# A recommender tower's last tile: products through DRAM member by member, and a layer moved behind the last sums

## What was changed

The last tile's products get a DRAM tensor of their own, with the member as its first dimension. An own row is then one run of 27 x 32 values (3,456 bytes) in SBUF and in DRAM; before, it was 27 runs of 32 values (128 bytes) in DRAM. The wrapped rows of all four members are issued by POOL, behind its gathers. The read back is one transfer for each part and member, 117 runs of 128 bytes, where it was one for each part, 117 runs of 512 bytes; SyncE issues those of members 0 and 1, ScalarE those of members 2 and 3. The semaphore counts follow. In the schedule, tile 14's second layer (`two`) goes behind the last sums.

```diff
     one, two, three = layers(LAST_Q)
     out += layers(LAST_Q - 1)[2] + [("pairs", LAST_Q, k) for k in range(PAIR_TILES)] + one
-    out += [("dense",)] + two
+    out.append(("dense",))
 
     for k in range(PAIR_TILES):
         out += [("pairs", LAST_Q + 1, k), ("sums", k)]
-    return out + three + sum(layers(LAST_Q + 1)[1:], [])
+    return out + two + three + sum(layers(LAST_Q + 1)[1:], [])
...
-    last_scratch = nc.dram_tensor("last_scratch", [2, FEATURES + SHIFTS, FEATURES, MEMBERS, GROUPS], F32).ap()
+    last_scratch = nc.dram_tensor("last_scratch", [FEATURES + SHIFTS, FEATURES, MEMBERS, GROUPS], F32).ap()
+
+    by_member = nc.dram_tensor("by_member", [MEMBERS, FEATURES + SHIFTS, FEATURES, GROUPS], F32).ap()
...
         def write_last(engine, members):
             engine.wait_ge(gram_taken, GRAM_BATCHES * TILES)
             for s in members:
-                write_own(engine, last_gram[1], last_scratch[1], s, own_out)
-            for s in members:
-                write_wrapped(engine, last_gram[1], last_scratch[1], s, wrapped_out)
-
-        def read_last(engine, k):
+                engine.dma_start(by_member[s, 0:FEATURES],
+                                 last_gram[1][first_row(s):first_row(s) + STRIP_COLS:IN_STRIP, s % IN_STRIP]
+                                 ).then_inc(own_out, 16)
+
+        def write_last_wrapped(engine):
+            engine.wait_ge(gram_taken, GRAM_BATCHES * TILES)
+            for s in range(MEMBERS):
+                engine.dma_start(by_member[s, FEATURES:, WRAP_F:],
+                                 last_gram[1][first_row(s):first_row(s) + IN_STRIP * SHIFTS:IN_STRIP, s % IN_STRIP, WRAP_F:]
+                                 ).then_inc(wrapped_out, 16)
+
+        def read_last(engine, members):
+            row = FEATURES * GROUPS
             engine.wait_ge(own_out, 16 * MEMBERS)
-            if k > 0:
-                engine.wait_ge(wrapped_out, 16 * MEMBERS)
-
-            engine.wait_ge(pairs_in[k], 16 * CHUNKS)
-            read_part(engine, last_scratch[1], GROUPS, TILE, k)
+            for k in range(PAIR_TILES):
+                if k == 1:
+                    engine.wait_ge(wrapped_out, 16 * MEMBERS)
+
+                engine.wait_ge(pairs_in[k], 16 * CHUNKS)
+                for s in members:
+                    first = by_member[s, 1 + PAIR_F * k, PAIR_F * k, :]
+                    src = bass.AP(tensor=first.tensor, offset=first.offset,
+                                  ap=[[row, SHIFTS], [row + GROUPS, PAIR_F], [1, GROUPS]])
+                    col = TILE + s * GROUPS
+                    engine.dma_start(raw_pairs[:, k, col:col + GROUPS], src).then_inc(pairs_in[k], 16)
...
             write_last(sp, range(2))
-            read_last(sp, 0)
-            read_last(sp, 2)
+            read_last(sp, range(2))
...
                         ).then_inc(gathered[n % ROW_SLOTS], 16)
+            write_last_wrapped(pool)
...
                 elif kind == "dense":
-                    read_last(act, 1)
+                    read_last(act, range(2, MEMBERS))
...
-                dve.wait_ge(pairs_in[k], 16 * (q + 1))
+                dve.wait_ge(pairs_in[k], 16 * (CHUNKS + (MEMBERS if q > LAST_Q else 0)) if q >= LAST_Q else 16 * (q + 1))
```

More of the change, by code:

```diff
@@ L363, in bounce_tile @@
                 for s in range(MEMBERS):
-                    write_own(sp, last_gram[0], last_scratch[0], s, scratch_out)
-                    write_wrapped(sp, last_gram[0], last_scratch[0], s, scratch_out)
+                    write_own(sp, last_gram[0], last_scratch, s, scratch_out)
+                    write_wrapped(sp, last_gram[0], last_scratch, s, scratch_out)
                 sp.wait_ge(mlp_ready, ACCS * (LAST_Q - 1) + H1_TILES)
@@ L369, in bounce_tile @@
                 for k in range(PAIR_TILES):
-                    read_part(sp, last_scratch[0], GROUPS, 0, k)
+                    read_part(sp, last_scratch, GROUPS, 0, k)
             def store(q):
```

## The computation

```python
e = jnp.stack([tbl_0[ids[:, 0]], ..., tbl_25[ids[:, 25]]], axis=1)
combined = jnp.concatenate([dense[:, None, :], e], axis=1)           # 2048 x 27 x 128
interactions = jnp.einsum('bfd,bgd->bfg', combined, combined)
z = jnp.concatenate([dense, interactions[:, _IU0, _IU1]], axis=1)    # 351 pairs
h = jnp.concatenate([z, dense], axis=1)
h = jnp.maximum(h @ W_top1 + b_top1, 0.0)    # 607 -> 512
h = jnp.maximum(h @ W_top2 + b_top2, 0.0)    # 512 -> 256
y = h @ W_top3                               # 256 -> 1
```

## Baseline

| | us |
|---|---|
| median of three runs (383.25 to 383.43) | 383.25 |
| the profiled execution | 384.75 |
| its span in the trace | 382.9 |
| TensorE busy (PE) | 347.1 (91%) |
| VectorE busy (DVE) | 235.6 (62%) |
| ScalarE busy (ACT) | 136.0 (36%) |
| GpSimd busy (POOL) | 265.9 (69%) |

### Its profile

The page is one execution under the profiler, slowest core; times in us unless marked ns, Lnnn a source line. Parts: engine busy times, 40 slices in busy tenths (PEclk is TensorE's granted clock), DMA queues, the critical chain, the costliest instruction groups (busy, mean ns, idle before and its releaser), DMA issues.

```text
span 382.9 us, 9759 instructions
## 1 busy us (share of the span) xinstructions
PE 347.1 (91%) x4144; PEld 321.6 (84%) x4144; DVE 235.6 (62%) x432; ACT 136.0 (36%) x302; POOL 265.9 (69%) x276
## 2 busy tenths in 40 slices
PE   0468866998999999999999999999999999999897
PEld 0467866997998899989998999979987999888786
DVE  2589974694855868477745876586745775530231
ACT  2334230432334332524252334433343334344301
POOL 6788776777777777777777777777777777775000
PEclk9989996999999999999999999999999999999996
DMA  7779553495838682569467443759287332645220
GB/s 179 252 294 250 154 98 91 64 179 138 116 73 170 145 116 56 132 145 119 102 81 196 117 104 72 157 156 118 56 111 172 112 103 63 145 111 116 42 43 0
DMA packets 63365, 47.35 MB, mean 124 GB/s; under 512 B 41733, under 2 KB 57317, under 8 KB 63322
## 3 DMA queue, kind: packets, MB, share of 16 engines
q1 hardware_dynamic: 52360, 28.52, 38.4%
q0 software_dynamic: 8704, 17.84, 17.1%
q10 hardware_dynamic: 2258, 0.37, 0.6%
HBM read 39.33 MB, written 7.36 MB: 122 GB/s over the span
## 4 chain that ended last, share of the span: by engine, by line
PE 54%; POOL 17%; DMA 9%; issue 9%; SPq 5%; DVE 3%; ACT 3%
PE turn_ps L483 23%; POOL rows L436 17%; PE mlp_ps L536 15%; PE gram_ps L466 9%; PE unit_ps L449 5%; DMA rows<-tbl,index 5%; DMA stage<-tbl 2%; SPq L340 2%; DVE halves L704 1%; DVE one_hot L695 1%; DMA raw_pairs<-gram_scratch 1%; SPq L297 1%; SPq L293 1%; DMA gram_scratch<-stage 1%; ACT halves L657 1%
## 5 line engine op out<-in xcount | busy, mean ns | idle before, releaser
L436 POOL DMA_INDIRECT rows<-tbl,index x272 | 265.7, 977 | 85.8 <-issue 78.9
L698 DVE TENSOR_TENSOR one_hot<-ids_sb,row_bank 128x512 fp32r<-128x512 int32 (+1 forms) x308 | 181.9, 623 | 89.0 <-PE turn_ps L483 82.6
L483 PE MATMUL turn_ps<-one_hot,halves 128*128 128x256 f32 x1248 | 207.0, 303 | 15.2 <-DVE one_hot L695 8.9
L483 PEld LDWEIGHTS turn_ps<-one_hot,halves 128*128 128x128 f32 x1248 | 172.9, 193 | 27.0 <-DVE one_hot L695 9.7
L586 ACT COPY emb<-unit_ps 128x384 f32<-128x384 f32 (+1 forms) x80 | 45.7, 571 | 49.8 <-PE unit_ps L449 48.0
L466 PE MATMUL gram_ps<-emb 128*54 128x54 f32 x2048 | 58.3, 214 | 2.9 <-ACT stage L604 1.2
L466 PEld LDWEIGHTS gram_ps<-emb 128*54 128x54 f32 x2048 | 54.1, 130 | 8.0 <-issue 2.5
L449 PE MATMUL unit_ps<-eye_sb,rows 128*128 128x128 f32 x272 | 45.2, 282 | 12.1 <-DMA rows<-tbl,index 12.0
L536 PE MATMUL mlp_ps<-pairs,wp 117*128 117x256 f32 (+1 forms) x288 | 49.1, 287 | 1.0 <-DVE pairs L723 1.0
L619 ACT COPY emb<-turn_ps 128x256 f32<-128x256 f32 (+1 forms) x80 | 25.8, 385 | 67.0 <-PE turn_ps L483 66.2
L536 PE MATMUL mlp_ps<-hidden,w_sb 128*128 128x256 f32 (+3 forms) x180 | 47.5, 370 | 1.9 <-ACT hidden L644 0.6
(11 more groups left out here) (37 smaller groups left out, 63.3 us busy)
## 6 DMA issues: line engine op xcount, KB each, us to landing
ids_sb<-picked_ids SPq DMA_DIRECT2D x32, 256.0 KB, 8.4
gram_scratch<-stage SPq DMA_DIRECT2D x28, 182.2 KB
rows<-tbl,index POOLq DMA_INDIRECT x272
stage<-tbl SPq DMA_DIRECT2D x6, 512.0 KB, 8.9
raw_pairs<-gram_scratch SPq DMA_DIRECT2D x21, 117.0 KB
emb<-tbl SPq DMA_DIRECT2D x2, 640.0 KB, 11.1
gram_scratch<-stage SPq DMA_DIRECT2D x28, 42.2 KB
x_tile<-x_t SPq DMA_DIRECT2D x16, 64.0 KB
```

What stands on the lines that cost most here:

```text
L436: nc.gpsimd.indirect_dma_start(out=rows[:, n % ROW_SLOTS, a, :], out_offset=None, in_=tables[f], in_offset=bass.IndirectOffsetOnAxis(ap=in ...
L483: last = nc.tensor.matmul(turn_ps[(NT * c + turn) % 2][:, a * CHUNK:(a + 1) * CHUNK], halves[:, half, at:at + DIM], one_hot[:, (PICKS * c ...
L698: nc.vector.tensor_tensor(one_hot[:, i % RING, 0:size], ids_sb[:, slot, 0:size], row_ps[:, at:at + 1].broadcast_to([P, size]), ALU.is_equa ...
```

## On the chip

The kernel now needs 1.4% more time.

The changed kernel takes 387.98 us (median of four, 386.64 to 389.51); the kernel before took 383.34 us beside it (383.25 to 384.61). The ratio is 1.0141, 95% interval 1.0092 to 1.0190: slower by 3.5 to 7.3 us, and outside the range. The profiled execution of the changed kernel took 388.03 us, with a span of 386.1 us against 382.9, so the traces show 3.2 us of the difference. The executions of one kernel scatter by some us, partly with TensorE's granted clock, and the ratios, like the mean clocks given further down, leave disturbed executions out, so they can differ from the ratio of two medians. The explanation rests on the traces of the last 25 us, one execution of each kernel, and the times support it.

What follows compares the result with a forecast made beforehand. The DRAM round trip narrowly bounds the kernel until the last sums, then TensorE's work, mostly at 1.2 GHz. End hardly moved (three quarters) or some 2.5 us earlier: about 0.65 us gained, 382.6 us, range 379.8 to 385.2.

Steps and rivals of the forecast that it cites:

- So the round trip ends last, narrowly.: Before the last sums: the last tile's DRAM round trip outlasts TensorE's filling work, leaving TensorE standing 0.9 us until 370.01.
- TensorE then begins the sums near 367.3 instead of 370.0.: Last sums: they start near 367.3 instead of 370.0, wait about 0.9 us for the second part, end near 373.
- the landing of the own rows: Last tile's write to DRAM: with 3,456-byte runs instead of 128-byte ones, own rows land some 3 us sooner, near 363.3.
- With the clock low as before the end hardly moves.: Kernel's end: hardly moves at the old low clock, weighed at three quarters; otherwise, clock kept up, some 2.5 us earlier.
- The price of the moved layer: Behind the last sums: tile 14's second layer adds 1.80 us at full clock, about 3.4 at half, plus 0.5 for relu.
- the credit against it: Before the moved layer: last sums begin near 367.3 instead of 370.0 and, after waits, end near 373.
- The strongest way to slower: Last tile's transfers: slow POOL writes and twelve issues delay the third part to 372.5, giving about 385.0 us.

## Looking back

### Why the prediction was wrong

**The main cause.** The moved second layer of tile 14 had filled the wait for the last tile's data, and in its new place it doesn't. TensorE stood 1.95 us instead of 0.91 before the last sums, and its clock was then at 1.2 GHz for 10.2 us instead of 6.8. Moving the layer alone, with the old transfers, gave a loss like that of the whole change: a ratio of 1.0224 (1.0078 to 1.0369) to the kernel before. The new transfers alone changed nothing: 0.9972 (0.9919 to 1.0025). Between the traces of the kernel before and the changed one, the stretch from the dense part to the last copy of the results grew by 3.02 us: 1.47 of it is standing, and 1.55 is the same 76 products at a lower clock.

**"So the round trip ends last, narrowly."** The forecast took it that the kernel before waits for the transfers. It does not: the chain that ended last goes from tile 14's second layer through its relu on the DVE to the split of the first part.

```profile
369.15 0.35 DVE hidden L727
369.50 0.14 DVE pairs L721
```

The first part lay ready behind that relu. In the kernel before it was split 9.52 us after the first write (359.89 to 369.41); with the layer moved away and the old transfers kept it was split at 8.89 us, and at 8.77 in a second such kernel, with eight useless products in the wait. So the transfers could gain nothing before the layer was moved, and once it was moved there were about 2 us to fill.

**"TensorE then begins the sums near 367.3 instead of 370.0."** This step failed by its size, and the rest hung on it: the sums began at 369.50, only 0.7 us earlier relative to the first write (9.38 against 10.12 us). The term that was mis-sized is the landing of the own rows: taken to come 3 us sooner, it came 1.1 us sooner (5.2 against 6.3 us after the first write). From the first read's issue to the sums the forecast had 4.0 us, and 4.2 were measured. Against the old transfers the first part gained next to nothing: split 8.77 us after the first write in the changed kernel, against the 8.89 and 8.77 above. What the writes gained, the reads gave back: the first part took 3.56 us from its first read's issue to its split, in two reads on each queue, against 2.55 in one read. So 1.80 us of useful work was taken out of a wait that still lasted 1.95 us.

**Why long runs bought so little.** The packet rows of one queue show it. First the kernel before, from 359.8 to 366.2 us, then the changed kernel, from 360.1 to 366 us; the columns are packets, MB and the share of all 16 DMA engines.

```profile
q1 hardware_dynamic: 1840, 0.23, 25.3%
```

```profile
q1 hardware_dynamic: 72, 0.19, 11.0%
```

The 1,840 hold the wrapped rows too, which the change gives to POOL's queue; the own rows had 1,476 of them, two transfers of 27 x 27 runs and 9 counts each (a count is the packet that reports a part as landed). With 20 times fewer packets they still needed 5.2 us to come back. Of these, 1.6 to 1.7 us went by from the first issue until the last transfer was under way, with the new writes and with the old; that transfer itself fell from 4.66 us (with the layer moved and the old transfers) to 3.57. The DMA engines' share was only 0.50 in 362 to 363 us. The Trainium skill ("DMA: Bandwidth & Descriptors", section "Why a DMA increments its semaphore by 16 and not by 1") states that a transfer issued by SyncE or ScalarE runs on the largest number of engines, up to 16, that divides the outermost sizes of both its source and its destination, and that each of them posts one count. An estimate by that rule is 9 engines for 27 rows. The trace agrees in number: 72 packets are two transfers of 27 runs and 9 counts each. Which engines they were isn't seen here, and no run spread the rows over more engines, so what holds the transfer at 3.57 us stays open.

**"With the clock low as before the end hardly moves."** The forecast took the low stretch as given, or as gone. It grew. Three traces with a wait of 1.70 to 2.08 us (the changed kernel, the kernel before with the layer moved alone, and the kernel before with its wait lengthened by two DVE operations) each have 10.2 us at 0.50. Two traces with that wait filled by products that nobody reads have none, and the filling shortened the tail (from the issue of the last tile's first write to the last copy) from 24.2 to 20.4 us in the changed kernel and from 24.6 to 19.6 us with the layer moved alone. The mean clock of the executions says the same: 0.969, 0.967 and 0.973 in the median with the long waits, 0.980 and 0.982 with them filled. With a wait of 0.9 us both occur: 6.8 us low in the kernel before, none in the kernel with the new transfers alone. The Trainium skill ("TensorE: Matmul & The Clock Gate", "Part 1: The HAM clock gate") says that the throttled state is the default one and that activity releases it. The filled and unfilled waits agree in so far: 1.00 against 0.50 after them. But activity did not release it at once: in the changed kernel the rows show 0.50 in nine successive microseconds (371 to 380 us) with TensorE busy all the time.

**The price of the moved layer**, 1.80 us at full clock, about 3.4 at half, and 0.5 us for its relu, was right, and the credit against it was not. With the layer moved alone and the wait filled, so that the clock stayed up, the kernel took 383.16 us against 381.88, ratio 1.0045 (1.0009 to 1.0082). Its tail took 19.64 us, against 18.04 in the trace with the old order and the new transfers, where the clock stayed up too: 1.6 us more, although the sums began 0.75 us earlier. The low clock adds the rest. With the layer moved alone the tail is 5.0 us longer than with the wait filled; in the kernel before, the low clock cost 3.2 (21.21 against 18.04). In the changed kernel the layer took 3.54 us, at the lower clock.

**The strongest way to slower, as forecast, was another one.** It had slow POOL issues and twelve reads delay the third part to 372.5 us. The third part was indeed split late, at 372.26, but TensorE reached it at 373.89 and waited for nothing there. POOL issued four writes in 2.07 us, not about 4. With the clock held up by filling the wait the twelve reads do become the limit: TensorE then waited 0.33 us for the second part and the third was split at 372.82, just before its first sum at 373.43. With the old transfers and the same filling the tail was 0.77 us shorter.

What stays open: the traces tell of single executions. The times of the kernel with the filled wait and the new transfers scatter too far (383.81 to 389.04 us) to show the gain seen in its trace. The times of the kernel with the lengthened wait (ratio 1.0065, 1.0021 to 1.0110) don't exclude that the wait cost its own length alone; the clock in its trace and in the median of its executions (0.973 against 0.984) speaks against it. Why a wait of 0.9 us was followed by a low clock in one trace and not in another isn't shown.

### What to carry to other kernels

Before work is moved out of a wait, show that the wait is gone: here the first part had to come about 2 us sooner than the old transfers brought it, and came 0.1 us sooner. Find out first what the wait is for: here the data lay ready behind an operation of another engine. A wait of TensorE near the end is priced at its length and at the clock of what follows; read the granted clock over the whole tail before and after. Longer runs shorten the transfer, not the issuing around it, and a read cut into more transfers can give the gain back.

### What the runs showed of the hardware that was not expected

Idle time of 1.7 to 2.1 us on TensorE was followed by 10.2 us at 1.2 GHz in one trace each of three kernels, though nearly every stretch in between was fully busy; after 0.9 us it was 6.8 us in one trace and nothing in another. Eight products that nothing reads, 1.95 us of work, took some 4 to 5 us off the tail of a kernel. Cutting the packets of the own rows' write from 1,476 to 72 on a queue brought its data back only 1.1 us sooner. A read of 14.6 KB took as long to come back as one of 58.5 KB (2.66 us in the changed kernel, 2.53 with the layer moved alone).
